# Two GNN layers: the next stage's first tiles are prepared inside the first stage, and the stores of B are waited for in the first layer

### Which function is being tuned?

```python
# x: 6250 x 128 nodes; src, dst: 100000 edges, sorted by dst
def layer0(node_features, row, col):          # row = src, col = dst
    msg_in = concatenate([node_features[row], node_features[col]], axis=-1)
    h = relu(msg_in @ Wm1 + bm1)              # 256 -> 256
    h = relu(h @ Wm2 + bm2)                   # 256 -> 256
    messages = h @ Wm3 + bm3                  # 256 -> 128
    agg = segment_sum(messages, col) / clip(count, 1.0)[:, None]
    node_in = concatenate([node_features, agg], axis=-1)
    return node_features + relu(node_in @ Wn1 + bn1) @ Wn2 + bn2

def layer1(z, edge_weight, src, dst):
    msgs = z[dst] @ Wd + z[src] @ Ws + edge_weight[:, None] * ww[None, :] + bm
    agg = where(deg > 0, segment_max(msgs, dst), 0)
    return relu(z @ W1a + agg @ W1b + b1) @ W2 + b2

x = layernorm(x + layer0(x, src, dst))
x = layernorm(x + layer1(x, edge_weight, src, dst))
```

### What was edited?

Edge tables are loaded after GpSimd's long memset, in another order, and `first_i` with them. SyncE no longer waits for the stores of B at the end of the first stage: between its last stores it loads masks and windows of tiles 0 to 3 (whose rows lie in the first chunks; the flag `late` now also says whether they do), and the wait for all of B stands after tiles 0 to 3 of the second stage, with the 14 loads of later weights behind it. The tables, the bias and the selections of tiles 0 and 1 are made in the first stage. GpSimd issues the gathers of two tiles there instead of four, and those of tiles 2 and 3 first thing in the second stage. The ring for x has three buffers instead of four. So that all this fits, buffers of later stages share memory with earlier ones (`z_all` with `bb_s`, and others like it, left out below).

```diff
+Q = 4
+NG = -(-NB // Q)
+RB = 4
+NEAR = 2 * U
+BEGUN = 2
...
             def _(pool):
@@ -221,24 +219,25 @@
                 pool.affine_select(out=diag[:, :], in_=diag[:, :], compare_op=ALU.not_equal, fill=1.0, base=1,
                                    pattern=[[-1, 2 * P]], channel_multiplier=1).then_inc(s_diag, 1)
                 pool.iota(node_i[:, :], pattern=[[P, NB]], base=0, channel_multiplier=1).then_inc(s_diag, 1)
+                pool.iota(lane_i[:, :], pattern=[[1, P]], base=0, channel_multiplier=0).then_inc(s_diag, 1)
+                pool.iota(nth_i[:, :], pattern=[[1, WIN]], base=1, channel_multiplier=0).then_inc(s_diag, 1)
+                pool.memset(agg[:, :], 0.0)
                 for out, in_ in (
+                    (two_i[:, :, :], d["dst_cur"].rearrange("(p a c) -> p a c", a=2, c=T)),
+                    (tile_first[:, :], d["tile_first"]),
                     (src[:, :], d["src"]),
-                    (two_i[:, :], d["dst_cur"].rearrange("(p c) -> p c", c=2 * T)),
-                    (tile_first[:, :], d["tile_first"]),
                     (tile_last[:, :], d["tile_last"]),
+                    (bm2[:, :], d["L0_gnn_bm2"]),
+                    (first_i[:, :], d["tile_first"][0, :].partition_broadcast(P)),
                     (wm2[:, :, :], d["L0_gnn_Wm2"].rearrange("(a p) n -> p a n", p=P)),
-                    (bm2[:, :], d["L0_gnn_bm2"]),
                     (dst[:, :], d["dst"]),
                 ):
                     pool.dma_start(out, in_).then_inc(s_edges, 16)
-                pool.iota(lane_i[:, :], pattern=[[1, P]], base=0, channel_multiplier=0)
-                pool.iota(nth_i[:, :], pattern=[[1, WIN]], base=1, channel_multiplier=0)
-                pool.memset(agg[:, :], 0.0)
                 pool.wait_ge(s_ia, U)
                 for r in range(RA):
                     pool.wait_ge(s_ast[r], uses(NG, RA, r))
                 pool.sem_inc(s_turn, 1)
-                for s in range(U):
+                for s in range(BEGUN):
                     for j in range(G):
                         pool.indirect_dma_start(ga[:, s, j, :], None, a_t, bass.IndirectOffsetOnAxis(
...
                              d["L0_gnn_Wm1"].rearrange("(a p) n -> p a n", p=P)).then_inc(s_wm1, 16)
                 for g in range(RX):
                     sp.dma_start(xb[:, g, 0:size(g), :], chunk(d["x"], g)).then_inc(s_x[g], 16)
-                    if g == 0:
-                        sp.dma_start(bm1[:, :], d["L0_gnn_bm1"].partition_broadcast(P)).then_inc(s_bm1, 16)
                 for g in range(NG):
                     nxt = g + RX
                     if nxt < NG:
@@ -264,14 +261,23 @@
                     sp.dma_start(chunk(a_t, g), a_s[:, g % RA, 0:size(g), :]).then_inc(s_ast[g % RA], 16)
                     if g >= LAG:
                         store_b(g - LAG)
+                    if g == NG - 2:
+                        sp.wait_ge(s_rel, 2)
+                        sp.dma_start(rel_t.rearrange("(p a c) -> p a c", a=2, c=T), rel_s[:, :, :]).then_inc(s_mask_st, 16)
                 for g in range(NG - LAG, NG):
                     store_b(g)
-                    if g == NG - LAG:
-                        sp.wait_ge(s_rel, 2)
-                        sp.dma_start(rel_t.rearrange("(p c) -> p c", c=2 * T), rel[:, :]).then_inc(s_mask_st, 16)
-                sp.wait_ge(s_mask_st, 16)
-                for r in range(RB):
-                    sp.wait_ge(s_bst[r], uses(NG, RB, r))
+                    if g == NG - LAG + 1:
+                        sp.wait_ge(s_mask_st, 16)
+                        sp.wait_ge(s_near, 1)
+                        for r in range(2):
+                            sp.wait_ge(s_bst[r], 16)
+                    if NG - LAG < g <= NG - LAG + U:
+                        s = g - NG + LAG - 1
+                        base = sp.value_load(near_i[0:1, s:s + 1], min_val=0, max_val=2 * Q * P - WIN)
+                        sp.dma_start(rel[:, s, :], rel_t[T * s:T * s + T].partition_broadcast(P)).then_inc(s_mask[s], 16)
+                        for part in range(2):
+                            sp.dma_start(win[WIN * part:WIN * part + WIN, s, :].bitcast(F32),
+                                         bb_t[bass.ds(base, WIN), H * part:H * part + H]).then_inc(s_win[s], 16)
 
             @block.tensor
             def _(pe):
@@ -308,6 +314,12 @@
                         product(1, g - LAG)
                     if g + 2 < NG:
                         turn(g + 2)
+                    if g == NG - 1:
+                        pe.wait_ge(s_edges, 8 * 16)
+                        for a in range(2):
+                            last = pe.matmul(bank[NG % 2][:, P * a:P * a + P], bm2[:, a:a + 1].to_broadcast([P, P]), ident,
+                                             start=(a == 0), stop=(a == 1))
+                        last.then_inc(s_bias_ps, 1)
                 for g in range(NG - LAG, NG):
                     product(1, g)
 
...
+                act.dma_start(bm1[:, :], d["L0_gnn_bm1"].partition_broadcast(P)).then_inc(s_bm1, 16)
...
                         high(g + 2)
                 for g in range(NG - LAG, NG):
                     b_high(g)
+                    if g == NG - LAG:
+                        act.wait_ge(s_bias_ps, 1)
+                        for c in range(2):
+                            act.copy(bias[:, H * c:H * c + H], bank[NG % 2][:, 0:H])
 
             @block.vector
             def _(dve):
...
                 dve.tensor_copy(wm1_hi[:, :], wm1[:, :]).then_inc(s_wm1_hl, 1)
                 dve.wait_ge(s_wm1_hl, 1)
                 dve.tensor_tensor(wm1_lo[:, :], wm1[:, :], wm1_hi[:, :].bitcast(F32), ALU.subtract).then_inc(s_wm1_hl, 1)
+                dve.wait_ge(s_diag, 5)
+                dve.tensor_copy(node[:, :], node_i[:, :]).then_inc(s_span, 1)
+                dve.tensor_copy(lane[:, :], lane_i[:, :])
+                dve.tensor_copy(nth[:, :], nth_i[:, :])
                 low(0)
                 low(1)
                 dve.wait_ge(s_bm1, 16)
@@ -373,55 +394,103 @@
                         b_low(g - LAG)
                     if g + 2 < NG:
                         low(g + 2)
-                    if g == 3:
-                        dve.wait_ge(s_edges, 7 * 16)
+                    if g == LAG + 1:
+                        dve.wait_ge(s_edges, 8 * 16)
                         for s in range(U):
                             dve.tensor_copy(ia[:, s, :], src[:, G * s:G * s + G]).then_inc(s_ia, 1)
+                        dve.tensor_copy(two_first[:, :], two_i[:, :, 0]).then_inc(s_span, 1)
+                    if g == LAG + 2:
+                        dve.wait_ge(s_span, 2)
+                        for c in range(2):
+                            dve.tensor_scalar(rel_s[:, c, :], two_i[:, c, :], two_first[:, c:c + 1],
+                                              None, ALU.subtract).then_inc(s_rel, 1)
+                    if g == LAG + 3:
+                        dve.tensor_copy(first_f[:, :], tile_first[:, :])
+                        dve.tensor_copy(tile_last_f[:, :], tile_last[:, :]).then_inc(s_span, 1)
+                        dve.tensor_scalar(near_i[:, :], tile_first[:, 0:U], float(2 * Q * P - WIN), None, ALU.min).then_inc(s_near, 1)
                 for g in range(NG - LAG, NG):
                     b_low(g)
                     if g == NG - LAG:
-                        dve.tensor_copy(two[:, :], two_i[:, :]).then_inc(s_span, 1)
-                        dve.tensor_copy(first_f[:, :], tile_first[:, :])
-                        dve.tensor_copy(tile_last_f[:, :], tile_last[:, :])
-                        dve.wait_ge(s_diag, 3)
-                        dve.tensor_copy(node[:, :], node_i[:, :]).then_inc(s_span, 1)
-                        dve.wait_ge(s_span, 2)
-                        for c in range(2):
-                            dve.tensor_scalar(rel[:, T * c:T * c + T], two[:, T * c:T * c + T], two[:, T * c:T * c + 1],
-                                              None, ALU.subtract).then_inc(s_rel, 1)
+                        dve.tensor_scalar(slot_i[:, :], dst[:, :], P - 1, None, ALU.bitwise_and).then_inc(s_const, 1)
+                        dve.wait_ge(s_span, 3)
...
+                    if g == NG - LAG + 2:
+                        dve.wait_ge(s_const, 1)
+                        dve.tensor_scalar(slot, slot_i[:, :], -1.0, None, ALU.mult).then_inc(s_const, 1)
+                        dve.memset(one[:, :], 1.0)
+                        dve.tensor_scalar(block_i[:, :], tile_first[:, :], 7, None, ALU.logical_shift_right)
+                        dve.tensor_scalar(first_i[:, :], first_i[:, :], P - 1, None, ALU.bitwise_and).then_inc(s_const, 1)
+                    if g == NG - LAG + 3:
+                        dve.wait_ge(s_const, 3)
+                        pads = E // P
+                        for p0, p1 in ((E % P, 64), (64, P)):
+                            dve.memset(slot[p0:p1, pads:pads + 1], 1.0)
```

(143 more changed lines are left out.)

107 lines of the change are left out of this document (45 added, 62 removed).

### Where does the old version spend its time?

How to read it: one execution, slowest core, us unless ns; L and a number is a source line. 1 busy time by engine, 2 the same in 40 slices (tenths; PEclk the granted TensorE clock), 3 DMA queues, 4 the chain that set the end, 5 groups by cost and what they waited for, 6 DMA issues and landing times. The chain is left out here.

```text
span 2270.8 us, 51317 instructions
## 1 busy us (share of the span) xinstructions
PE 2080.2 (92%) x13520; PEld 1924.5 (85%) x13520; DVE 1540.3 (68%) x3253; ACT 1054.6 (46%) x2630; POOL 1515.9 (67%) x1585
## 2 busy tenths in 40 slices
PE   7399999999999999999899689899989899898887
PEld 7399999999999999999799478778778777687776
DVE  6388989898999999898576445444545445445454
ACT  3287777777878787878566111111111111111111
POOL 3377777777777777777100577777777777777774
PEclk9699999999999999999899655555555655655665
DMA  8655555555555555555323333333333333333332
GB/s 325 224 154 153 150 153 152 154 154 151 155 151 154 153 155 154 150 156 150 83 76 103 76 82 83 83 84 82 82 85 82 82 85 82 82 85 82 82 84 48
DMA packets 192447, 276.04 MB, mean 122 GB/s; under 512 B 43027, under 2 KB 148150, under 8 KB 190854
## 3 DMA queue, kind: packets, MB, share of 16 engines
q0 software_dynamic: 63184, 155.71, 26.0%
q1 hardware_dynamic: 129206, 119.65, 18.5%
HBM read 247.43 MB, written 27.75 MB: 121 GB/s over the span
## 5 line engine op out<-in xcount | busy, mean ns | idle before, releaser
L1373 POOL DMA_INDIRECT gp<-p_t,ia x784 | 744.2, 949 | 409.9 <-issue 210.9
L505 POOL DMA_INDIRECT ga<-a_t,ia x768 | 739.6, 963 | 275.8 <-issue 238.0
L1568 ACT COPY rowed<-psum 128x512 f32<-128x512 f32 x196 | 114.9, 586 | 858.2 <-PE psum L1480 858.2
L696 PE MATMUL psum<-wm_hi,h_hi 128*128 128x256 f32 x1568 | 457.3, 292 | 10.2 <-DVE h_lo L897 9.5
L698 PE MATMUL psum<-wm_hi,h_lo 128*128 128x256 f32 x1568 | 441.1, 281 | 0.0
L697 PE MATMUL psum<-wm_lo,h_hi 128*128 128x256 f32 x1568 | 441.0, 281 | 0.0
L1617 DVE TENSOR_TENSOR_SCAN sc<-pen,sc,psum 128x512 f32<-128x512 bf16 x196 | 250.7, 1279 | 199.3 <-PE psum L1471 198.3
L1489 PEld LDWEIGHTS psum<-pick,rowed 128*128 128x128 f32 x1568 | 341.7, 319 | 1.4 <-DVE pick L1625 0.7
L1489 PE MATMUL psum<-pick,rowed 128*128 128x64 f32 x1568 | 339.6, 395 | 0.3 <-issue 0.3
L1471 PE MATMUL psum<-diag,gp 128*128 128x128 f32 x784 | 203.3, 409 | 115.5 <-DMA gp<-p_t,ia 115.3
L696 PEld LDWEIGHTS psum<-wm_hi,h_hi 128*128 128x128 f32 x1568 | 296.6, 189 | 10.8 <-DVE h_lo L897 9.8
(11 more groups left out here) (171 smaller groups left out, 3331.3 us busy)
## 6 DMA issues: line engine op xcount, KB each, us to landing
rel<-rel_t SPq DMA_DIRECT2D x196, 128.0 KB
win<-bb_t SPq DMA_DIRECT2D x392, 64.0 KB
pen<-pen_t SPq DMA_DIRECT2D x196, 128.0 KB, 3.1
ga<-a_t,ia POOLq DMA_INDIRECT x784
gp<-p_t,ia POOLq DMA_INDIRECT x784
bb_t<-bb_s SPq DMA_DIRECT2D x12, 1024.0 KB, 9.2
a_t<-a_s SPq DMA_DIRECT2D x12, 512.0 KB, 4.5
xa<-in_x SPq DMA_DIRECT2D x50, 64.0 KB, 1.9
```

Of the source, the lines that this page charges most:

```text
L505: pool.indirect_dma_start(ga[:, s, j, :], None, a_t, bass.IndirectOffsetOnAxis(ap=ia[:, s, j:j + 1], axis=0)).then_inc(s_g[s], 16)
L696: pe.matmul(out, h1_hi[:, q, k, here], wm2_hi[:, k, :], start=(jj == 0 and k == 0), stop=False)
L1373: pool.indirect_dma_start(gp[:, s, j, :], None, p_t, bass.IndirectOffsetOnAxis(ap=ia[:, s, j:j + 1], axis=0)).then_inc(s_g[s], 16)
```

### How long did it take before?

| | before |
|---|---|
| time, median of 3 runs | 2272.28 us (2272.23 to 2274.22) |
| the profiled execution: its own time / its span | 2272.61 us / 2270.8 us |
| PE busy, share of the span | 2080.2 us (92%) |
| GpSimd (POOL) busy | 1515.9 us (67%) |
| VectorE (DVE) busy | 1540.3 us (68%) |
| ScalarE (ACT) busy | 1054.6 us (46%) |
| DMA, mean rate | 122 GB/s |
| granted TensorE clock, mean | 0.794 of full speed |

### What was expected?

The prediction took transfers to bound the first stage and PE the loop. Stage end 72.5 us, passage 3.1 us and first layers 4.9 us put the loop's start near 80.5 us, 20.4 us less: 2252 us, range 2246 to 2260.

### What happened to the run time?

The kernel now needs 1.3% less time.

The changed kernel takes 2244.06 us (2242.04 to 2246.59, 4 runs) against 2273.25 us (2272.23 to 2274.65) for the kernel before on the same chip: ratio 0.9871, 95% interval 0.9859 to 0.9883, 29.2 us less. The prediction was 2252 us, with 2246 to 2260 as its range; the direction is right, the gain is larger than forecast and the time lies outside the range. The profiled execution took 2242.04 us, its span is 2240.1 us, 30.7 us less than the span before.

The account below looks back on a forecast made before the run.

Parts of the forecast that it names:

- That the loop's pace would stay: Loop over 196 tiles: PE is busy without a gap, so bringing its first second-layer matmul forward brings the end forward.
- When the first stage would end: End of first stage: last of B and two selections done at 72.5 us, 4 us later than 68.3 us.
- The passage: Between first and next stage: 3.1 us from the last store's landing to PE's start.
- the two first layers: Ahead of the loop: two first layers need 4.9 us, without the 9.5 us of waiting for the tables.
- the forecast 20.4: Start of the loop: first second-layer matmul near 80.5 us instead of 100.94 us, 20.4 us less.
- The way to the other side: Loop: fewer gathers ahead and 14 loads cost 0.13 us per tile, 25 us in all, 2277 us; slower 0.03.

### Why was the prediction wrong?

**What set the outcome.** The change gained 29.2 us. In the traces the loop over the tiles starts 11.1 us earlier (at 89.83 instead of 100.94 us), and lasts 19.9 us less (989.5 instead of 1009.4 us). The larger part, the shorter loop, came from where buffers lie in SBUF and not from the order of work. With `h1_hi` and `h1_lo`, the stationary operands of the second layer's matmuls, put back to their old place modulo 512 in the changed kernel (and all buffers behind them moved by 512 bytes, which keeps their place modulo 512), the loop lasted 1008.2 us, so 18.7 of the 19.9 us were gone, and the kernel took 2259.51 us, 0.9941 (0.9925 to 0.9958) of the kernel before. That is what the earlier start is worth without the lucky placement: 0.6%, against 1.3% for the whole change. The other 1.2 of the 19.9 us are about what the first tile gained by not being waited for. In the kernel before PE stood still for 9.5 us ahead of the loop, had a granted clock of 0.50 (1.2 GHz) in its first 2 us, and took 4.40 us for the first tile's 24 second-layer matmuls; in the changed kernel the clock was 1.00 (2.4 GHz) there and they took 2.87 us.

**That the loop's pace would stay.** The prediction reasoned that whatever brings the first second-layer matmul forward brings the end forward by as much, since PE is busy without a gap in the loop. It took the pace as given, and this is the step that failed most, with 19.9 us. In the loop PE was busy all of the time before and after, but the time of a matmul was not a constant: 24 matmuls of the same shape took 2.83 us instead of 2.93. Kernels that differ in the order of work kept their pace (1009.4 us with three buffers for x in the kernel before; 990.0 us with a later memset and 990.1 us with early edge loads in the changed kernel), while kernels that differ only by gaps between buffers did not: moving the streaming operand `wm2` by 288 bytes in the kernel before gave 996.6 us and a kernel 15.0 us faster (2.1 us of it from an earlier start of the loop, for which no cause is seen), and moving `h1` by 32 bytes and what follows by 64 in the changed kernel gave 1002.7 us.

**What of this is shown, and what is open.** Shown: the pace depends on where buffers start. Moving `h1` alone modulo 512 changes it, moving `wm2` alone modulo 512 changes it, and putting `h1` back suffices to lose nearly all of the gain. Shown too is that the place of these two operands is not all. In the kernel before, `h1` at the changed kernel's place gave 7.9 us modulo 512 and 7.3 us modulo 16384, not 19.9, and only every fourth tile was fast there (2.83 us for its 24 matmuls, 2.91 us for the others); with `wm2` moved it was two of every four (2.82 and 2.91 us). Since `h1` has two buffers, every second tile uses the same operand addresses, so something that repeats every four tiles has a part: the rings of four for the gathered rows of A, the masks and the windows of B, the PSUM bank of the segment sum, or the loop's body of four tiles. None of these was moved alone. Not shown is a rule. Tiles of 2.82 or 2.83 us came as a steady pattern only in the layouts in which `h1_hi` starts 64 bytes behind `wm2_hi` modulo 512; where it was 96, 352 or 384 bytes no tile took less than 2.89 us. A start of `h1` at a multiple of 64 bytes gave nothing (1012.5 us). Which reads or writes get in each other's way is not seen in any trace. The Trainium skill says, in "SBUF — State Buffer", section "Who interferes with whom", that TensorE has two read ports of its own, one for the moving operand and one for weight loads, independent of each other, and that it waits on no one. In this case the profile shows no wait either, but the durations differ by 4 ns a matmul with the placement, and on this point the measurement decides.

**When the first stage would end.** The prediction let the stage end with the last of B and the first two selections, 4 us beyond the last row of B before, at 72.5 us, because tile loads share SyncE with the last stores and edge loads share the transfers. The sharing was right, its size was not, and neither was what comes last: the selections end at 80.1 us, and SyncE puts out its last store at 83.3 us, 10.8 us later than forecast. Before the change SyncE put out six stores in 14.8 us. After it, a store, the read of the window's base, the mask (`rel`) and the two windows (`win`) of a tile stand in line:

```profile
64.44 0.34 SPq L277 DMA_DIRECT2D rel<-rel_t  x1
64.99 3.01 SPq L279 DMA_DIRECT2D win<-bb_t  x2
68.04 1.82 SPq L249 DMA_DIRECT2D bb_t<-bb_s  x1
70.64 0.34 SPq L277 DMA_DIRECT2D rel<-rel_t  x1
71.17 2.22 SPq L279 DMA_DIRECT2D win<-bb_t  x2
73.44 0.89 SPq L249 DMA_DIRECT2D bb_t<-bb_s  x1
75.16 0.33 SPq L277 DMA_DIRECT2D rel<-rel_t  x1
75.68 2.26 SPq L279 DMA_DIRECT2D win<-bb_t  x2
77.99 0.62 SPq L249 DMA_DIRECT2D bb_t<-bb_s  x1
79.93 0.34 SPq L277 DMA_DIRECT2D rel<-rel_t  x1
80.45 1.79 SPq L279 DMA_DIRECT2D win<-bb_t  x2
82.28 1.06 SPq L249 DMA_DIRECT2D bb_t<-bb_s  x2
```

In this timeline of SyncE's queue in the changed kernel a tile's turn takes 4.5 to 6.2 us. From the issue of the last store of A to the last of B pass 24.8 us (58.5 to 83.3) instead of 20.3 us (48.3 to 68.6): 4.5 us more in the stretch with the tiles' loads, which were not taken out alone. The other 10.2 us had built up before that, as the last store of A is issued at 57.44 instead of 47.29 us. Of these, three buffers for x instead of four cost 4.6 us when tried alone in the kernel before (51.86 us), a part of the change that the prediction did not price at all. Another 3.5 us stand at the first store of A (19.48 instead of 15.97 us). Of the last 2 us, 1.0 us is the issue of the mask's store, which now stands ahead of the last store of A; the rest is not assigned. That these parts add up was not tried.

**A hold-up that nobody priced.** GpSimd's 11.05 us memset was moved ahead of the edge loads, and VectorE's cast of Wm1, 0.43 us before, met it and took 6.78 us: it ended 0.3 us after the memset. With the memset put behind the cast it took 0.43 us again, and with the memset begun 0.19 us ahead of it 11.22 us. Its price at the end of the stage was not isolated. Without it the first store of A came 5.2 us earlier, but in that run the edge loads came 6.2 us later, and the loop started no earlier (90.34 us); where it was 4.4 us longer, the loop started 4.1 us later. By the Trainium skill, "SBUF — State Buffer", section "Who interferes with whom", VectorE's copies and casts can take a port pair shared with GpSimd, and the second to issue is blocked for the whole of the other's instruction. The casts here agree: 6.78 and 11.22 us when issued behind the memset, 0.43 us without it.

**The passage and the two first layers.** The prediction's other two terms were the passage into the next stage and the first layer of two tiles. Both came out near the forecast. PE starts 2.2 us after SyncE's last issue (3.1 us forecast), and from there to the loop's first second-layer matmul pass 4.3 us (4.9 us forecast). Together the earlier start was 9.3 us short of the forecast 20.4: 10.8 - 0.9 - 0.6.

**The way to the other side.** A slower loop from eight gathers ahead instead of sixteen and from 14 loads among the tiles' did not come: in the whole loop PE's transposes wait 1.0 us for gathered rows of A. The two errors had opposite signs: 19.9 us of gain were not foreseen, and 9.3 us of the foreseen gain did not come. They cancelled in part, so that the time was only 8 us off the forecast 2252 us. With the placement put back, the kernel's 2259.5 us lies just inside the forecast range, though the earlier start was worth 12.7 us and not 20.4.

### What carries over to other kernels?

When a change moves buffers, compare the mean duration of the main matmuls before and after, group by group, before crediting the order of work: here 4 ns of 281 in three groups of 1568 matmuls were worth more than the reordering. If they differ, put the operands back with gaps (224 and 288 bytes here) and time that alone. In a kernel that TensorE bounds a few gaps are worth a try: one of 288 bytes ahead of `wm2`, with one of 224 behind it, gave the kernel before 0.7%. Look at the durations tile by tile as well: a median over all tiles hid that half of them were fast. When loads are put between stores of one queue, price the issuing engine's turn (4.5 to 6.2 us here, waits included), not only the bytes.

### What did the runs show of the hardware?

- Matmuls of one shape (128x128 stationary, 256 columns, fp32r) at the same granted clock of 1.00, with no wait, took 0.118 us each, or 0.121 to 0.122 us (2.83 us, or 2.90 to 2.94 us, for 24 in the changed kernel with `h1` as it is or moved by 288 bytes), with nothing changed but where their operands and other buffers start in SBUF. The eight layouts gave 1630, 1635, 1637, 1647, 1650, 1650, 1657 and 1667 of the loop's matmuls in 200 us.
- With the same operand addresses and the same layout, the 24 matmuls took 2.83 us in one tile of four and 2.91 us in the others (kernel before with `h1` moved), or 2.82 us in two of four (with `wm2` moved).
- The distance from `wm2_hi` to `h1_hi` modulo 1024 does not set it alone: 576 bytes gave 1650 with `h1` moved and 1657 with `wm2` moved, and 64 bytes gave 1650 in the kernel before and 1667 in the changed one.
- After 9.5 us in which PE stood still, its granted clock was 0.50 (1.2 GHz) in the next 2 us, and 24 matmuls took 4.40 us; where it had been at work for 4.3 us, the clock was 1.00 (2.4 GHz) in the next 2 us, and they took 2.87 us.
- VectorE's fp32 cast from SBUF to SBUF, issued during GpSimd's memset, ended 0.3 us after it and took 6.78 or 11.22 us, while subtractions that read PSUM and SBUF took 0.69 us during that memset in the kernel before and in the changed kernel with the memset put later.
